# A perceiver layer: the point at which GpSimd splits the weights of keys and values in the query stage

### Which function is being tuned?

```python
def rms_norm(x, w, eps=1e-6):
    var = jnp.mean(x * x, axis=-1, keepdims=True)
    return w * (x * jax.lax.rsqrt(var + eps))

# hidden_states = _layernorm(x): 32 x 64 x 256; encoder_hidden_states = ctx: 32 x 1601 x 256
q = (hidden_states @ Wq).reshape(B, S, 16, 128)
k = (encoder_hidden_states @ Wk).reshape(B, S_enc, 4, 128)
v = (encoder_hidden_states @ Wv).reshape(B, S_enc, 4, 128)
q, k = rms_norm(q, q_norm_w), rms_norm(k, k_norm_w)
scores = jnp.einsum('bqhd,bkhd->bhqk', q, k) * scale   # k, v repeated for their 4 query heads
out = jnp.einsum('bhqk,bkhd->bqhd', jax.nn.softmax(scores), v)
x = x + out.reshape(B, S, 2048) @ Wo
```

### Which lines change?

GpSimd waits for the eighth `xn_ready`, which VectorE gives with the last normalised tile of the second group, before it waits for the weights and makes the four instructions that split them.

```diff
@@ -204,6 +204,8 @@
                 pool.affine_select(out=fold[:], in_=fold[:], compare_op=ALU.not_equal, fill=1.0, base=-32 * k,
                                    pattern=[[0, Q32], [-1, 32]], channel_multiplier=1).then_inc(consts, 1)
             deviation(1)
+
+            pool.wait_ge(xn_ready, 2 * TPG)
             pool.wait_ge(kv_loaded, 32)
             for n, (hi, lo) in enumerate(((d["wk_hi"], d["wk_lo"]), (d["wv_hi"], d["wv_lo"]))):
                 pool.tensor_copy(hi[:], kv_raw[:, n]).then_inc(kv_step, 1)
```

### What did one profiled run look like?

How to read it: one execution, slowest core, us unless ns; L and a number is a source line. 1 busy time by engine, 2 the same in 40 slices (tenths; PEclk the granted TensorE clock), 3 DMA queues, 4 the chain that set the end, 5 groups by cost and what they waited for, 6 DMA issues and landing times. The chain is left out here.

```text
span 3465.7 us, 80852 instructions
## 1 busy us (share of the span) xinstructions
PE 3216.7 (93%) x22266; PEld 3080.7 (89%) x22266; DVE 2465.0 (71%) x6777; ACT 2073.3 (60%) x4099; POOL 1417.7 (41%) x1087
## 2 busy tenths in 40 slices
PE   7999999999999999999999999999999996876464
PEld 6899999999999999999999999999999995765353
DVE  6577777777777777777777777777777774676311
ACT  6666666666666666666666666666666663221232
POOL 5454444444444444444444444444444431110585
PEclk9999999999999999999999999999999998987787
DMA  5322222222222222222222222222222227331588
GB/s 201 128 78 78 81 79 79 79 77 77 77 78 77 77 77 77 77 77 77 77 78 81 78 78 80 77 77 77 77 78 77 77 79 168 69 74 58 136 209 201
DMA packets 246636, 316.69 MB, mean 91 GB/s; under 512 B 96432, under 2 KB 197424, under 8 KB 246576
## 3 DMA queue, kind: packets, MB, share of 16 engines
q1 hardware_dynamic: 225856, 246.21, 22.3%
q10 hardware_dynamic: 8432, 50.86, 4.1%
q0 software_dynamic: 12288, 18.88, 2.8%
HBM read 263.59 MB, written 52.28 MB: 91 GB/s over the span
## 5 line engine op out<-in xcount | busy, mean ns | idle before, releaser
L667 POOL TENSOR_TENSOR attn_kT_lo<-attn_kT_raw,attn_kT_hi 128x416 fp32r<-128x416 f32 (+1 forms) x512 | 497.0, 971 | 937.7 <-DVE attn_kT_hi L811 937.7
L900 DVE TENSOR_TENSOR attn_pT<-attn_pT 128x512 fp32r<-128x512 f32 (+1 forms) x896 | 575.8, 643 | 124.4 <-ACT attn_pT L784 111.7
L1020 PE MATMUL attn_o_ps<-attn_pT,attn_v_hi 128*128 128x256 f32 (+1 forms) x3328 | 642.4, 284 | 7.5 <-DVE attn_pT L900 1.9
L883 DVE CUSTOM_DVE_ANT_0 attn_probs<-attn_s,attn_row_b 128x416 f32<-128x416 f32 (+1 forms) x1024 | 571.0, 567 | 55.7 <-PE attn_s L989 55.2
L735 ACT ACTIVATE attn_probs<-attn_probs,attn_shift,attn_rqb 128x801 f32<-128x801 f32 (+1 forms) x512 | 538.0, 1051 | 76.9 <-DVE attn_shift L926 76.9
L1020 PEld LDWEIGHTS attn_o_ps<-attn_pT,attn_v_hi 128*128 128x128 f32 (+1 forms) x3328 | 549.5, 188 | 33.3 <-DVE attn_pT L900 24.4
L784 ACT ACTIVATE attn_pT<-attn_pT 128x512 fp32r<-128x512 f32 (+1 forms) x896 | 500.5, 559 | 123.3 <-PE attn_pT L1003 123.0
L847 DVE TENSOR_TENSOR attn_v_lo<-attn_v,attn_v_hi 128x512 fp32r<-128x512 f32 (+1 forms) x448 | 292.0, 652 | 374.5 <-ACT attn_v_hi L759 374.5
L1003 PE MATMUL attn_pT<-handed_ident,attn_probs 128*128 128x128 f32 (+1 forms) x3328 | 512.9, 273 | 2.4 <-ACT attn_probs L735 0.6
L759 ACT ACTIVATE attn_v_hi<-attn_v 128x512 fp32r<-128x512 f32 (+1 forms) x448 | 254.2, 567 | 391.8 <-PE attn_v L967 331.7
L1020 PE MATMUL attn_o_ps<-attn_pT,attn_v_lo 128*128 128x256 f32 (+1 forms) x1664 | 464.1, 279 | 0.0
(11 more groups left out here) (194 smaller groups left out, 6211.8 us busy)
## 6 DMA issues: line engine op xcount, KB each, us to landing
attn_row_b<-scratch_rows SPq DMA_DIRECT2D x128, 544.0 KB, 3.8
attn_row_b<-scratch_rows SPq DMA_DIRECT2D x128, 416.0 KB, 3.6
kept_c_raw<-ctxT ACTq DMA_DIRECT2D x31, 1602.0 KB, 7.9
scratch_qT<-query_qw SPq DMA_DIRECT2D x16, 1024.0 KB, 4.4
attn_q_raw<-scratch_qT SPq DMA_DIRECT2D x32, 512.0 KB, 3.2
scratch_oT<-attn_oT SPq DMA_DIRECT2D x128, 128.0 KB, 1.8
rec_oT<-scratch_oT SPq DMA_DIRECT2D x32, 512.0 KB, 6.3
scratch_rows<-attn_factors_T SPq DMA_DIRECT2D x520, 1.9 KB, 1.3
```

Source lines behind the costliest of these rows:

```text
L667: pool.tensor_tensor(kT_lo[:, h % 2, a:z], kT_raw[:, g % 2, 0:z - a], kT_hi[:, h % 2, a:z], ALU.subtract).then_inc(kT_lo_ready, 1)
L883: dve.tensor_tensor_reduce(out=probs[:, h % 2, q, a:z], in0=s_bank(n)[:, 0:z - a], in1=krb[:, a:z], scale=1.0, scalar=LOWEST, op0=ALU.mult ...
L900: dve.tensor_tensor(pT[:rows, bank, 0:n, 1], pT_ps[bank][:rows, 0:n], pT[:rows, bank, 0:n, 0], ALU.subtract).then_inc(pT_lo_ready, 1)
L1020: last = pe.matmul(o_ps[:], v[:n, hh // 2, t, head], pT[:n, bank, i, low], start=t == 0 and n3 == 0, stop=t == NT - 1 and n3 == 2)
```

### How long did it take before?

| | before |
|---|---|
| time, median of 3 | 3471.07 us |
| profiled execution, its own time | 3467.48 us |
| its span | 3465.7 us |
| mean granted clock of TensorE | 0.966 |
| TensorE busy | 3216.7 us (93%) |
| VectorE busy | 2465.0 us (71%) |
| ScalarE busy | 2073.3 us (60%) |
| GpSimd busy | 1417.7 us (41%) |

### What was predicted before the run?

TensorE was taken to bound the query stage, except while waiting for the second group's normalised rows. Shorter normalisation (4.79 us) and kept clock (1.52 us) sum to 6.3 us: 3471.07 - 6.3 = 3464.8 us, range 3462.5 to 3468.0 us.

### Did it help?

The kernel needs nearly the same time, 0.26% less.

| | before | after |
|---|---|---|
| time, median of 8 | 3470.88 us (3466.43 to 3475.18) | 3461.79 us (3459.58 to 3464.28) |
| ratio after / before | | 0.9974, 95% interval 0.9964 to 0.9984 |
| profiled execution, its own time | 3467.48 us | 3462.09 us |
| its span | 3465.7 us | 3460.3 us |
| mean granted clock | 0.966 | 0.965 |

The kernel is 9.1 us faster by the medians (3470.88 - 3461.79), and 5.4 us by the spans of the two profiled executions. In time, the interval of the ratio runs from 5.6 to 12.5 us faster (0.0016 and 0.0036 of 3470.88).

A forecast was written before the change was run, and what follows sets the result against it.

The forecast's parts named there:

- The first term: Query stage, second group: the four normalisations become 6.13 - 1.34 = 4.79 us shorter, so TensorE's wait falls to about 0.8 us.
- The second term: TensorE's restart after the wait, slow at 1.2 GHz: 3.41 us becomes 1.89 us, giving back 1.52 us.
- The prediction's condition: The 1.52 us at TensorE's restart is given back only if the short wait keeps the clock.
- DMA set aside as the cause: Second group's normalisations: DMA does not slow them, being nearly idle (share 0.05) from 26 to 28 us.
- The slower side: Heads after the normalisation: moved splits stretch VectorE's reductions and low halves by 7.5 us, ending near 3474 us; chance 0.04.
- The price of about 3474 us: Forecast time if about 4.7 us of VectorE work in the following heads grows by the splits' 7.5 us.
- the last one of the sum: From the query stage to the kernel's end: the 6.3 us gain arrives whole, 3471.07 - 6.3 = 3464.8 us.
- the undisturbed one: Query stage, third group: its four normalisations take 1.34 us, the length expected for the second group without splits beside it.

### Why the prediction missed: the mechanism and its size were right, the total was not

**The cause.** The kernel became faster because TensorE no longer waits for normalised rows that GpSimd's work was delaying. That is worth 6.3 us in the query stage, by two terms that the runs show. Before the change, GpSimd's splits of the weights ran beside VectorE's four normalisations of the second group. Each of the first three, 0.40 us long by itself, lasted until a whole split was through (2.35, 1.12 and 2.50 us, beside splits of 2.35, 1.09 and 2.34 us), and the fourth, with no split beside it, took 0.40 us. So TensorE stood still for 5.61 us. With the splits behind, the normalisations take 1.34 us and TensorE waits 0.58 us. With the stall put back by other work on VectorE and the splits still behind, TensorE waited 5.59 us and attention started at 118.66 us, against 118.43 us before the change and 112.11 us with it. The total time of that kernel, 3474.63 us, is spoilt for this purpose: VectorE stood still for 4.88 us near the end of its attention stage, and its attention, recurrent and expert stages together were 6.6 us longer than before. With a stall of the same length made by only three instructions, the time was 3469.47 us, against 3471.01 us for the kernel before and 3461.50 us for the changed kernel beside it.

**The first term, 4.79 us of shorter normalisation:** right. TensorE's first transpose of the second group moved from 29.55 to 24.74 us, 4.81 us.

**The second term, 1.52 us given back because the clock no longer falls in the wait:** right. The stretch from the transposes to the head after next went from 3.41 to 1.90 us. With the stall left as it was and TensorE kept busy through it by 22 matmuls whose result nothing reads, the stretch took 1.89 us although it began no earlier. The granted clock from 30 to 32 us was 1.00 in that kernel and 0.50, that is 1.2 GHz, in the kernel before, and the same pair of matmuls took 0.63 and 1.05 us. That the clock is the whole of it is read from these rows; no run here separates it from another cost of standing still. The prediction's condition, that the short wait keeps the clock, held for the 0.58 us measured. It did not hold for half of the change: with only the values' splits moved behind, a wait of 2.53 us left the clock at 0.59 from 28 to 30 us.

**DMA set aside as the cause of the slow normalisations, since it was nearly idle while they were still slow:** right. After the change the four normalisations take 1.34 us with DMA at a share of 0.79 from 22 to 24 us and 0.86 from 24 to 26 us. The Trainium skill's page "SBUF — State Buffer", section "Who interferes with whom", says the same in general: a VectorE instruction in a mode of two ports, such as `tensor_scalar` can enter, and a GpSimd instruction exclude each other for a whole instruction, and DMA takes no part. This case's traces agree where the splits are concerned, by the pairs of lengths under the cause. With only the keys' splits left in front, one normalisation took 2.36 us and the three others 0.40 us each. The section also lets a VectorE instruction with two inputs in SBUF collide with reads of GpSimd, and the trace agrees: beside the moved splits `w_lo` took 1.64 us, and 1.18 us when the splits were further away.

**The slower side, that the splits would stretch the work of the following heads:** it happened only to that one `w_lo`, by 0.46 us, and TensorE did not wait for it. The reductions kept their 0.70 us. The price of about 3474 us set on this case is not what its numbers give with both terms counted, 3471.07 - 6.3 + 7.5 = 3472.3 us; it comes to 3473.8 us if the clock is not given back either.

**The step that failed** is the last one of the sum, "I expect the gain to reach the end whole: 3471.07 - 6.3 = 3464.8 us", together with the range of 3462.5 to 3468.0 us set around it. The gain reached the start of the attention stage as 6.32 us, but the median fell by 9.1 us, to 3461.79 us, 0.7 us under the range. The reason given, that TensorE is the busiest engine up to the end of the stage, speaks of the query stage alone; what the three later stages would add was put at nothing without a reason. It measured 9.1 - 6.3 = 2.8 us, with an interval from -0.7 to 6.2 us. The later stages do not keep their lengths from one profile to the next. This is the length of each in the profiled executions, in us (attention: to the first matmul of the recurrent stage; recurrent: to the first transpose of the experts; experts: to the end of the span):

| kernel | attention starts | attention | recurrent | experts | span |
|---|---|---|---|---|---|
| before | 118.43 | 2765.79 | 348.77 | 232.7 | 3465.7 |
| changed | 112.11 | 2764.41 | 350.19 | 233.6 | 3460.3 |
| changed, a second comparison | 112.22 | 2765.03 | 351.55 | 233.6 | 3462.4 |
| all splits moved on to 82 us | 112.88 | 2765.96 | 351.28 | 233.7 | 3463.8 |
| only the values' splits moved | 116.46 | 2766.38 | 345.71 | 233.2 | 3461.7 |
| before, TensorE kept busy in the wait | 117.06 | 2764.80 | 343.12 | 233.1 | 3458.1 |
| changed, stall by 3 VectorE instructions | 120.01 | 2765.90 | 351.10 | 233.6 | 3470.6 |
| changed, stall by 15 VectorE instructions | 118.66 | 2771.39 | 346.69 | 235.8 | 3472.5 |

The recurrent stage alone spreads over 343.1 to 351.6 us, more than the 6.3 us of the query stage, in code that is the same in all of them. The times spread as much: 3463.09 to 3474.98 us for 33 executions of the kernel before on one chip. The three executions known when the range was set lay within 3.1 us of each other, and the range reached 2.3 us below the forecast and 3.2 us above it.

**What stays open** is whether the part beyond 6.3 us is real. Two comparisons gave 9.1 us (5.6 to 12.5) and 7.6 us (4.2 to 11.1), and the splits moved much further back gave 5.2 us (2.1 to 8.3). All three intervals hold 6.3 us. Gains of 7.6 and 5.2 us would both have lain in the range, so the miss by 0.7 us may be chance; that is not shown. No stage shows where 3 us more would come from: the attention stage of the changed kernel is 1.4 and 0.8 us shorter than before in its two profiles, where the other kernels without the long standstill scatter over 2764.80 to 2766.38 us, and its recurrent stage is 1.4 and 2.8 us longer. The prediction gave within 0.2% a chance of 0.60 and faster by over 0.2% one of 0.36; the second came about, at 0.26%. The interval, 0.16% to 0.36%, holds the line of 0.2%, so which side the median fell on is partly luck.

### What carries over to other kernels?

Where a short VectorE instruction on the way to TensorE lasts several times its usual length, set it beside GpSimd's instructions in small windows of the timeline: if their ends coincide pair by pair, that points to GpSimd's work holding it up. Here, moving that work by a few microseconds took TensorE's wait from 5.61 to 0.58 us, and a place 57 us further back let the next stage start as early. Count the clock that TensorE loses in a wait as a term of its own, from the time that the same heads take after a short wait. A gain of 6.3 us is small beside the 11.9 us over which 33 executions of one kernel of 3.5 ms spread. Take the range for such a gain from the spread of many executions, not from three, and judge the change by when the next stage starts.

### What did the runs show of the hardware that was not expected?

- Not every GpSimd instruction holds up a normalisation. The power of `rq` ran from 53.00 to 63.56 us before the change, and the four normalisations of the third group, from 53.59 us on, took 1.34 us within it. After the change it was the same, 47.25 us for the normalisations and 46.66 to 57.22 us for the power. This is its row before:

```profile
53.00 10.56 POOL L197 TENSOR_TENSOR handed_rq<-handed_msq,query_neg_half 128x64 f32<-128x64 f32 x1 [1.50 <-DVE handed_msq L260]
```

It had begun first and reads SBUF, so by the section "Who interferes with whom" of the Trainium skill's page "SBUF — State Buffer" it should have held VectorE off to its end; here the measurement decides, and this instruction did not. So the third group, which the prediction took as the undisturbed one, was not free of GpSimd, only of its splits.
- The exclusion costs GpSimd too: its keys' low half took 3.27 us beside `w_lo` after the change. With the splits moved to 82 us and behind, it took 2.41 us, although VectorE's reductions ran beside it there too.
- The clock did not fall at once. TensorE stood from 23.94 us, the stretch from 24 to 26 us shows a granted clock of 1.00, and the next one, to 28 us, 0.51. In the kernel whose TensorE was kept busy through the wait, it also stayed at 1.00 over the change of stage, where before it fell (0.50 in the stretch from 119 to 121 us); by the first scores of the attention stage, at 140.02 and 142.81 us, that kernel was 2.8 us ahead and not 1.4 us.
- Fifteen small instructions more in VectorE's program went with a standstill of 4.88 us, without a releaser, about 2,790 us later and in another stage. The other kernels have one at the same batch too, of 2.1 to 2.8 us, and the instruction that it falls on differs: before, it is a sum of the softmax's denominators (`attn_den`, 2.12 us), with three more instructions a pass over the scores (`attn_probs`, 2.77 us). What ties its place and length to the program was not tried. It is a reason to keep the program short in such experiments.
